# Time mixing with scan factors made on ScalarE, one clipped bonus factor, and weight turns dealt out anew

### Which function is being tuned?

```python
def _wkv(k, v, time_decay, curr_w):
    decay = -jnp.exp(time_decay)
    ...
    def step(carry, kv):
        num, den, norm = carry
        kt, vt = kv
        ct = curr_w + kt
        cn = jnp.maximum(ct, norm)
        e_prev = jnp.exp(norm - cn)
        e_cur = jnp.exp(ct - cn)
        out = (e_prev * num + e_cur * vt) / (e_prev * den + e_cur)
        dpn = decay + norm
        new_norm = jnp.maximum(dpn, kt)
        e_d = jnp.exp(dpn - new_norm)
        e_k = jnp.exp(kt - new_norm)
        return ((e_d * num + e_k * vt, e_d * den + e_k, new_norm), out)
...
    xk = sx + mix_k * (x - sx)
    xv = sx + mix_v * (x - sx)
    xr = sx + mix_r * (x - sx)
    r = jax.nn.sigmoid(jnp.einsum('bth,oh->bto', xr, Wr))
    k = jnp.einsum('bth,oh->bto', xk, Wk)
    v = jnp.einsum('bth,oh->bto', xv, Wv)
    wkv, num, den, norm = _wkv(k, v, time_decay, current_token_weight)
    rwkv = jnp.einsum('bth,oh->bto', r * wkv, Wo)
    out = residual + rwkv
```

### Which lines change?

The scan factors are now made from one difference, k + bonus - top: ScalarE clips it twice with a bias (decay + bonus, and its negative) and takes the exponentials, where VectorE made two more differences. The two clipped bonus factors become one, clipped at 40, which multiplies `v` and is added to `num` and `den`. The first batch's values are projected from mixed rows with the plain weight, as the keys are. The rows `xn` move from ScalarE to VectorE. The first batch's gating stands behind the second batch's divisor on VectorE; ScalarE inverts and gates batch by batch, with table loads drawn ahead by one-element activations. Of the fourth block's weights two groups are turned ahead of each batch's out projection, then two and six, 12 in all, and 12 in the expert choice: seven before the picks, as before, and five after them where there were two. The transposes at the end of time mixing go from 50 to 18.

```diff
@@ -118,8 +118,8 @@
             (self.expert_bias[:], ins["L1_ffn_expert_bias"].partition_broadcast(P)),
         ]
         self.f_in_total = 16 * len(self.ffn_loads)
-        self.turned_early = (range(0, 7), range(7, 11), range(11, 15))
-        self.turned_late = range(15, len(self.all_tiles()))
+        self.turned_early = (range(0, 2), range(2, 4), range(4, 6), range(6, 12))
+        self.turned_late = range(12, len(self.all_tiles()))
         self.turn_banks = range(4, 8)
 
...
         ec = w_nat[:].rearrange("p i c h -> p (i c h)").rearrange("p (c b t) -> p c b t", c=C, b=B)
         ed = xl[:].rearrange("p t d -> p (t d)").rearrange("p (c b t) -> p c b t", c=C, b=B)
         LN_W, LN_B, MIX_K, MIX_V, MIX_R, DECAY, BONUS = range(7)
         out_rows = core.ps[:, 0:4, :].rearrange("p a (s d) -> p (a s) d", s=2)
         BEFORE = -3.0e38
-        STAY_WARM = 50
+        STAY_WARM = 18
+        CAP = 40.0
 
         w_in, vec_in = [sem(f"wkv_w_in_{n}") for n in range(4)], sem("wkv_vec_in")
...
@@ -460,8 +464,9 @@
                 def project(i, b):
 
                     pe.wait_ge(w_kept, 1 if i == KEY else 4)
-                    if i == KEY:
-                        pe.wait_ge(mix_ready, b + 1)
+                    folded = i == KEY or (i == VALUE and b == 0)
+                    if folded:
+                        pe.wait_ge(mix_ready, b + 1 if i == KEY else B + 1)
                     pe.wait_ge(xs_ready, C * (b + 1))
                     if i == GATE:
                         pe.wait_ge(k_kept, C * (b + 1))
@@ -469,9 +474,10 @@
                         out = ps[:, bank_of[i] + 2 * b + o, :]
                         for c in range(C):
                             cols = slice(o * P, (o + 1) * P)
-                            if i == KEY:
-                                last = nc.tensor.matmul(out, w_t[:, i, c, cols], mixed[:, c, b, :], start=c == 0,
-                                                        stop=c == C - 1)
+                            if folded:
+                                last = nc.tensor.matmul(out, w_t[:, i, c, cols] if i == KEY else w_plain[:, c, cols],
+                                                        mixed[:, c, b, :] if i == KEY else mixed_v[:, c, :],
+                                                        start=c == 0, stop=c == C - 1)
                             else:
                                 nc.tensor.matmul(out, w_t[:, i, c, cols], xs[:, c, b, 1:], start=c == 0, stop=False)
                                 last = nc.tensor.matmul(out, w_prev[:, i - 1, c, cols], xs[:, c, b, :T], start=False,
@@ -498,16 +504,16 @@
 
                 pe.wait_ge(v_kept, C * B)
                 pe.wait_ge(xn_ready, NT)
-                add_rows(0)
-                pe.wait_ge(r_kept, C * B)
+                for b in range(B):
+                    add_rows(b)
                 pe.wait_ge(core.f_in, core.f_in_total)
-                core.turn_groups(pe, core.turned_early[0], core.turn_banks)
-                project_out(0)
-                core.turn_groups(pe, core.turned_early[1], core.turn_banks)
-                add_rows(1)
-                project_out(1)
-                core.turn_groups(pe, core.turned_early[2], core.turn_banks)
-                idle = core.turned_early[2][0]
+                for b in range(B):
+                    pe.wait_ge(r_kept, C * (b + 1))
+                    core.turn_groups(pe, core.turned_early[b], core.turn_banks)
+                    project_out(b)
+                for groups in core.turned_early[B:]:
+                    core.turn_groups(pe, groups, core.turn_banks)
+                idle = core.turned_early[-1][-1]
                 pe.wait_ge(sem("ffn_w_replaced"), idle + 1)
                 for n in range(STAY_WARM):
...
@@ -552,58 +558,79 @@
                         last = a(w_prev[:, i - 1, c], turned, ACT.Copy, scale=rest[:, i - 1, c:c + 1])
                     last.then_inc(w_kept, 1)
 
+                def keep_projected(i, dst, b, o, kept):
+                    first = 4 if i == KEY else 0
+                    act.wait_ge(proj, C * (B * i + b) + o + 1)
+                    nc.scalar.copy(dst[:, o, b, :], ps[:, first + 2 * b + o, :]).then_inc(kept, 1)
+
                 keep_rows(0)
                 keep_weight(KEY)
                 keep_rows(1)
-                for i in (VALUE, GATE, OUT):
-                    keep_weight(i)
                 a(decay[:], vec[:, DECAY, :], ACT.Exp).then_inc(decay_exp, 1)
-
-                def keep_projected(i, dst, b, kept):
-                    first = 4 if i == KEY else 0
-                    for o in range(C):
-                        act.wait_ge(proj, C * (B * i + b) + o + 1)
-                        nc.scalar.copy(dst[:, o, b, :], ps[:, first + 2 * b + o, :]).then_inc(kept, 1)
-
-                for b in range(B):
-                    keep_projected(KEY, k, b, k_kept)
-                for b in range(B):
-                    act.wait_ge(d_ready, C * (b + 1))
-                    a(ea[:, :, b], diff[:, :, b], ACT.Relu).then_inc(clipped, 1)
-                    a(eb[:, :, b], diff[:, :, b], ACT.Relu, scale=-1.0).then_inc(clipped, 1)
-                    act.wait_ge(scaled_ready, (C + 1) * (b + 1))
-                    a(ed[:, :, b], ed[:, :, b], ACT.Exp).then_inc(scan_exp, 1)
-                    a(ec[:, :, b], ec[:, :, b], ACT.Exp).then_inc(scan_exp, 1)
-                    keep_projected(VALUE, v, b, v_kept)
-                    act.wait_ge(clipped, 2 * b + 2)
-                    a(ea[:, :, b], ea[:, :, b], ACT.Exp, scale=-1.0).then_inc(cur_prev_exp, 1)
-                    a(eb[:, :, b], eb[:, :, b], ACT.Exp, scale=-1.0).then_inc(cur_prev_exp, 1)
-                act.wait_ge(shift_ready, 1)
-                for t in range(NT):
-                    a(xn[:, t, :], x[:, t, :], ACT.Identity, scale=norm.inv[:, t:t + 1], bias=shift[:, t:t + 1]) \
-                        .then_inc(xn_ready, 1)
+                act.wait_ge(w_turned, VALUE + 1)
+                nc.scalar.copy(w_plain[:].rearrange("p c o -> p (c o)"), ps[:, VALUE, :])
+                keep_projected(KEY, k, 0, 0, k_kept)
+                keep_weight(VALUE)
+                keep_projected(KEY, k, 0, 1, k_kept)
+                keep_weight(GATE)
+                keep_weight(OUT)
+                for o in range(C):
+                    keep_projected(KEY, k, 1, o, k_kept)
+
+                def scan_factors(b):
+
+                    act.wait_ge(after_bonus_ready, 1)
+                    for c in range(C):
+                        act.wait_ge(d_ready, C * b + c + 1)
+                        a(ed[:, c, b], diff[:, c, b], ACT.Relu, scale=-1.0, bias=after_bonus[:, 0, c:c + 1]) \
+                            .then_inc(scan_clipped, 1)
+                        a(ec[:, c, b], diff[:, c, b], ACT.Relu, bias=after_bonus[:, 1, c:c + 1]) \
+                            .then_inc(scan_clipped, 1)
+                    act.wait_ge(scan_clipped, 2 * C * (b + 1))
+                    a(ed[:, :, b], ed[:, :, b], ACT.Exp, scale=-1.0).then_inc(scan_exp, 1)
+                    a(ec[:, :, b], ec[:, :, b], ACT.Exp, scale=-1.0).then_inc(scan_exp, 1)
+
+                def bonus_factor(b):
+
+                    a(ea[:, :, b], diff[:, :, b], ACT.Relu, scale=-1.0, bias=cap[:]).then_inc(clipped, 1)
+                    act.wait_ge(clipped, b + 1)
+                    a(ea[:, :, b], ea[:, :, b], ACT.Exp, scale=-1.0, bias=cap[:]).then_inc(bonus_exp, 1)
+
+                scan_factors(0)
+                for o in range(C):
+                    keep_projected(VALUE, v, 0, o, v_kept)
+                bonus_factor(0)
+                scan_factors(1)
+                bonus_factor(1)
+                for o in range(C):
+                    keep_projected(VALUE, v, 1, o, v_kept)
 
                 def invert(b):
+                    a(warm[:, 1 + 2 * b:2 + 2 * b], core.ones[:, 0:1], ACT.Ln)
                     act.wait_ge(den_ready, b + 1)
                     a(ed[:, :, b], ed[:, :, b], ACT.Ln).then_inc(den_inverse, 1)
                     act.wait_ge(den_inverse, 2 * b + 1)
                     a(ed[:, :, b], ed[:, :, b], ACT.Exp, scale=-1.0).then_inc(den_inverse, 1)
 
-                invert(0)
-                for b in range(B):
+                def gates(b):
+                    a(warm[:, 2 + 2 * b:3 + 2 * b], core.ones[:, 0:1], ACT.Sigmoid)
                     for o in range(C):
                         act.wait_ge(proj, C * (B * GATE + b) + o + 1)
                         a(r[:, o, b, :], ps[:, 4 + 2 * b + o, :], ACT.Sigmoid).then_inc(r_kept, 1)
-                core.keep_groups(act, core.turned_early[0], core.turn_banks)
-                invert(1)
-                core.keep_groups(act, core.turned_early[1], core.turn_banks)
+
+                for b in range(B):
+                    invert(b)
+                    gates(b)
+                a(warm[:, 5:6], core.ln_eps[:], ACT.Sqrt)
+                for groups in core.turned_early[:B]:
```

(75 more changed lines are left out.)

### What does the profiler show before the change?

One profiled execution on the slowest core, in us unless ns is written; L12 is line 12 of the kernel. 1 busy time (PEld: TensorE's weight loads), 2 busy tenths in 40 slices (PEclk: granted clock), 3 DMA queues, 4 the chain that ended last, 5 costly groups with the idle time before them and its releaser, 6 DMA issues. The chain is left out here.

```text
span 430.6 us, 10855 instructions
## 1 busy us (share of the span) xinstructions
PE 375.4 (87%) x4358; PEld 300.6 (70%) x4358; DVE 293.8 (68%) x717; ACT 263.0 (61%) x545; POOL 101.0 (23%) x154
## 2 busy tenths in 40 slices
PE   1999999898679996899996799888699989998992
PEld 0544479788558775789855656568588879997892
DVE  5799999677723666767783367777879756652555
ACT  1869894577533678883445346764965526773433
POOL 6297002500000000400006330004007720002760
PEclk9999999989979998999999999999889999999998
DMA  7797500000000000000000000000001254222322
GB/s 219 213 361 228 183 0 2 2 1 2 0 2 2 2 3 2 4 3 0 2 0 3 4 4 5 3 3 2 0 2 49 100 176 155 99 101 95 100 85 97
DMA packets 18956, 24.87 MB, mean 58 GB/s; under 512 B 2582, under 2 KB 17068, under 8 KB 18860
## 3 DMA queue, kind: packets, MB, share of 16 engines
q1 hardware_dynamic: 17372, 19.99, 14.3%
q0 software_dynamic: 1536, 4.20, 3.0%
HBM read 18.02 MB, written 9.18 MB: 63 GB/s over the span
## 5 line engine op out<-in xcount | busy, mean ns | idle before, releaser
L1601 PE MATMUL ps<-third,ident 128*128 128x160 f32 (+39 forms) x186 | 36.8, 347 | 1.4 <-DVE area L2002 1.1
L1601 PEld LDWEIGHTS ps<-third,ident 128*128 128x128 f32 x186 | 28.6, 190 | 8.8 <-DVE third L1982 4.7
L2586 POOL DMA_INDIRECT stored<-results_dram,slots x16 | 17.5, 1092 | 51.7 <-DMA results_dram<-stored 47.1
L1812 ACT ACTIVATE area<-ps,own_side 128x512 f32<-128x512 f32 (+2 forms) x18 | 16.0, 1017 | 20.9 <-PE ps L1580 20.9
L2338 PE MATMUL ps<-xm_r,gate_r 128*128 128x512 f32 x96 | 26.3, 411 | 2.6 <-DVE xm_r L2608 1.9
L1982 DVE TENSOR_TENSOR third<-area 128x124 f32<-128x124 f32 (+15 forms) x31 | 27.8, 896 | 1.0
L1870 ACT COPY area<-third 32x128 f32<-32x128 f32 x64 | 18.9, 295 | 12.3 <-DVE third L2043 11.1
L2352 PE MATMUL ps<-down_r,hidden_r 128*128 128x256 f32 x192 | 25.2, 283 | 1.3 <-issue 1.2
L2338 PE MATMUL ps<-xm_r,up_r 128*128 128x512 f32 x96 | 26.2, 411 | 0.0
L2352 PEld LDWEIGHTS ps<-down_r,hidden_r 128*128 128x128 f32 x192 | 24.2, 189 | 2.7 <-issue 1.4
L2581 POOL DMA_INDIRECT rows_dram<-xm,slots x16 | 19.6, 1223 | 27.2 <-DVE owner L2655 22.6
(11 more groups left out here) (399 smaller groups left out, 999.0 us busy)
## 6 DMA issues: line engine op xcount, KB each, us to landing
stored<-in_L_ffn_sw_dram SPq DMA_DIRECT2D x3, 1024.0 KB
stored<-in_L_ffn_w_dram SPq DMA_DIRECT2D x1, 2048.0 KB
results_dram<-stored SPq DMA_DIRECT2D x2, 1024.0 KB, 4.5
stored<-rows_dram SPq DMA_DIRECT2D x1, 1920.0 KB, 10.2
x<-L_attn_hidden_state_dram SPq DMA_DIRECT2D x4, 256.0 KB, 3.4
out_dram<-x SPq DMA_DIRECT2D x4, 256.0 KB, 2.2
rows_dram<-L_attn_hidden_state_dram SPq DMA_DIRECT2D x1, 896.0 KB
stored<-rows_dram SPq DMA_DIRECT2D x1, 768.0 KB, 5.2
```

The lines of the kernel that those rows point to most:

```text
L1601: last = nc.tensor.matmul(summed_rows(run, start, run[1], j + 1), ident[:], new_terms(j, start, run[1]), start=False, stop=True, skip_grou ...
L1812: last = a(spread_rows(r, count, side), rows, ACT.Copy, scale=core.own_side[:, side:side + 1])
L2586: nc.gpsimd.indirect_dma_start(found[:, k, t, :], None, core.results_dram, bass.IndirectOffsetOnAxis(slots[:, k, t:t + 1], 0)) \
```

### How fast was the old version?

| before | |
|---|---|
| median of 3 runs | 434.44 us (433.7 to 439.55) |
| the profiled execution | 432.66 us, its span 430.6 us |
| TensorE matmul busy | 375.4 us (87%) |
| VectorE busy | 293.8 us (68%) |
| ScalarE busy | 263.0 us (61%) |
| mean granted TensorE clock | 0.973 |

### What was predicted before the run?

VectorE was taken to bound time mixing; 434.4 - 7.5 + 2.0 + 5.5 = 434.4 us, plus 1.1 us for a lower clock, gave 435.5 us. Range 429 to 442 us, with 0.79 for within 2%.

### Did it help?

The changed kernel takes 434.69 us (median of 20 runs, 431.41 to 438.84), the kernel before 432.83 us (20 runs, 428.26 to 440.86). Ratios here leave disturbed runs out, medians don't, so the two differ a little.

A forecast was written before the change was run, and what follows sets the result against it.

The forecast's parts named there:

- VectorE bounds time mixing: Time mixing: VectorE hardly waits from first scan to last gating product; the out projection's end moves 7.5 us earlier.
- The stage's end gives 2.0 us back: End of time mixing: six weight copies, then 18 transposes at 0.11 us each, end 2.0 us past VectorE's end.
- The five late groups and the 64 transposes behind them: End of the expert choice: turns wait for copies until about 111.4, the 64 transposes end at 118.5; costs 5.5 us.
- a lower clock: End of the expert choice: TensorE idles some 5 us ahead of the turns, so 1.1 us is added.
- The sum: Whole kernel: 434.4 - 7.5 + 2.0 + 5.5 = 434.4 us, with 1.1 us for a lower clock 435.5 us.
- The strongest way to slower: End of the expert choice: all 64 transposes at 0.30 us take 19.4 us, 12.3 more; the kernel takes 446.7 us.
- If the warming were hidden: End of the expert choice: were the 64 warming transposes hidden after all, the kernel would be near 429 us.

### Why the prediction held, and which step was off

The main cause of the result is the order of TensorE's queue at the end of the expert choice. Three more weight groups were left for it, each waits for a ScalarE copy that stands behind eight normalisings, and the 64 warming transposes stand behind the groups. The attention started 8.07 us after VectorE's last sum, where it had been 0.51 us. This wait fell to 3.12 us with the 64 moved ahead of the third late group, and to 0.52 us with the 64 left out or with three groups moved back to time mixing. With the weight turns alone put into the kernel before, it took 1.0221 times its time; with three groups moved back to time mixing, the changed kernel took 0.9856 times the time of the kernel before instead of 1.0059.

- VectorE bounds time mixing, and the change takes 7.5 us off its path. Right: its last sum there ended at 69.31 us, against 76.83 us, 7.52 us less. The eight row tiles it took over cost 3.16 us, against an estimated 2.8, and the trace shows no wait of VectorE from the first scan to the last gating product. With three weight groups moved back from the expert choice, the changed kernel was 6.2 us faster than the one before; in its trace the expert choice starts 3.7 us earlier.
- The stage's end gives 2.0 us back, 18 transposes at 0.11 us. This is the term that was most mis-sized: 3.8 us were given back. The transposes took 4.00 us, 0.22 us each: TensorE had waited 3.05 us for copies just before, and the granted clock was 0.53 to 0.56 there. The price had been taken from a row at full clock, for a spot behind a wait. With nine groups turned there instead of six, the same 18 took 2.19 us. The page "TensorE: Matmul & The Clock Gate" of the Trainium skill, in its part on the HAM clock gate, has two levels, 1.2 and 2.4 GHz, with the low one after idling. By that rule the measured 0.11 us would become an estimated 0.22, and the trace agrees.
- The five late groups and the 64 transposes behind them cost 5.5 us, and a lower clock 1.1 more. Right in mechanism, and 1.0 us short in size: 6.6 us foreseen, and VectorE's wait ahead of the attention grew by 7.56 us. The low clock came as feared and took more than its 1.1 us: the 64 took 8.46 us against 7.15, and they began 3.4 us after ScalarE turned from normalising to its copies (107.95 against 104.57), where 2.3 had been foreseen. The expert choice as a whole grew by 6.9 us only, from 36.17 to 43.09, since VectorE's own way through it was 0.64 us shorter in this trace, at a higher granted clock early in the block. Nothing in the prediction had that.
- The sum: -7.5, +3.8, +7.6 and -0.6 leave the attention 3.2 us late, where the prediction had -7.5, +2.0, +5.5 and +1.1, that is +1.1. The profiled pair ends 4.0 us apart, the timed runs 2.6 us (1.6 to 3.5). The forecast, within 2% and rather above than below, was right in both, though the loss is clear of noise and larger than the 1.1 us. That 435.5 us came so close to 434.69 is partly luck: the kernel before measured 432.83 here and not 434.44, from where the same sum gives 433.9.
- The strongest way to slower, all 64 transposes at the early 0.30 us, didn't come about: they averaged 8.46 / 64 = 0.13 us.
- If the warming were hidden, the prediction said, about 429 us, 5.5 us less than before. Moving the 64 ahead of the third late group gave 0.9892 of the time before (0.9781 to 1.0003), a median of 425.98 us against 432.39. The size agrees and the way only in part: in its trace the attention starts 1.5 us and not 5.5 us earlier than in the kernel before, since 3.5 us stay lost at the end of time mixing and VectorE still waits 3.12 us for the last turns. The rest lies behind the attention's start.

Not shown: whether the change's other pieces (the plain weight for the first batch's values, the table loads drawn ahead) matter singly. No run takes them apart.

### What carries over to other kernels?

A saving on the engine that bounds a stage counts only up to the stage's end: look there for what every other engine still has queued. TensorE took its queue in order: 64 warming transposes that depend on nothing started only behind a wait of 4.83 us for a late copy. Such filler belongs ahead of the wait that it is to bridge. And price work behind a wait at TensorE's low clock: here the same transposes cost 0.11 or 0.22 us.

### What did the runs show of the hardware?

A switch of ScalarE between table sets cost the load alone. ScalarE's timeline of the changed kernel around its first inversion, Ln and then Exp:

```profile
41.59 1.04 ACT L611 ACTIVATE xl<-xl 128x1024 f32<-128x1024 f32 x1
42.65 1.28 ACT L613 ACT_TABLE_LOAD   x1
43.95 1.06 ACT L613 ACTIVATE xl<-xl 128x1024 f32<-128x1024 f32 x1
```

The load takes 1.28 us, and the next activation starts 0.02 us behind it: 1.30 us from start to start. The page "ScalarE: Activation LUTs" of the Trainium skill, in "What ACT_TABLE_LOAD costs", puts a switch to another set at about 2.66 us, with a drain of 1.38 beside the load; the drain isn't seen here, and the measurement decides.

A clip whose bias is a tile costs more than one without. Groups by line and form, one of the kernel before and one of the changed kernel, the mean in ns after the busy time:

```profile
L572 ACT ACTIVATE ea<-diff 128x1024 f32<-128x1024 f32 x2 | 2.1, 1057 | 1.0 <-DVE diff L684 1.0
```

```profile
L595 ACT ACTIVATE ea<-diff,cap 128x1024 f32<-128x1024 f32 x2 | 2.3, 1148 | 0.0
```

1,057 against 1,148 ns for the same 1,024 elements: 91 ns more. The same section of that page gives some 93 ns for each operand that is a pointer to one value a partition, and the trace agrees.

Code that no experiment touched, from the attention's start to the end of the span, took 317.1 and 317.9 us in the kernel before and the changed one; 312.2, 312.4 and 313.3 us with the 64 transposes moved, left out, and moved with the 18 gone; 313.3 us with the turns alone, 317.1 us with three groups moved back and 318.7 us without the 18. The granted clock of the attention's first 20 us doesn't sort the short from the long: 0.83 before and with the change, 1.00 with the 64 moved, 0.81 with them left out. Over the whole stretch it does, nearly: 0.98 in the two shortest, 0.95 in the longest, 0.96 in the changed kernel and with three groups moved back, and 0.97 in the other three, of which two took 313.3 us and one 317.1 us. The timed runs show the same: of 20 runs of the changed kernel the fastest took 431.41 us at a mean granted clock of 0.971, the slowest 438.84 us at 0.945. Whether the edits or chance made the clock differ there is open, as there is one trace of each kernel. The ratios above hold these 5 us and the block starts don't, so a ratio can show more than its edit moved in the first two blocks.
